# A decoder layer on eight cores: cross attention of two tiles at once in TensorE's array, small operations to GpSimd, and new instruction lists

## The edit

- Context scores: two matmuls with the 64 columns of ctx each, written to partitions 0 to 63 (first tile) and 64 to 127 (second tile) of one bank, in place of one with ctx twice. gelu and the gate then handle `[n * 64, 128]` in place of `[128, n * 128]`.
- Gated product: each tile contracts over its own 64 rows of the array, into a bank of its own; ctx is loaded into both halves of `ctx_sb`, and the zeros go.
- The variance of `unit_stats` (scaling and epsilon) goes from VectorE to GpSimd; `halves(3)` and `halves(4)` go to GpSimd too. `quant_floor` goes; `quant_scale` takes the reciprocal root in, and the output step is a step of its own.
- The sums of |w| are added over the two halves on GpSimd, and TensorE multiplies once by ones.
- `input_with_bias` goes by halves; all lists are split into finer calls and reordered.

```diff
+        def crossed(u, j):
+
+            return (place_a(u) if j == 0 else place_b(u))[:, 0:C]
...
+            for j in range(2):
+                sp.dma_start(ctx_sb[j * F:(j + 1) * F], ctx_kv).then_inc(ld_ctx, 16)
...
             def unit_rstd(k, u):
 
                 pool.wait_ge(stats_ready[k], u + 1)
+                if UNITS[u][2] == 2:
+                    link(nc.gpsimd.tensor_scalar(var[k][u][:], st[k][u][:, :, 2], 1.0 / C, LN_EPS, ALU.mult, ALU.add))
+                else:
+                    link(nc.gpsimd.tensor_scalar(var[k][u][:], mv[k][u][:, 1:2], LN_EPS, None, ALU.add))
                 nc.gpsimd.tensor_tensor(rstd[k][u][:], var[k][u][:], mhalf[:, 0:UNITS[u][2]], ALU.pow)\
                     .then_inc(rstd_ready[k], 1)
...
             def gelu(u):
                 act.wait_ge(h_psum, u + 1)
-                nc.scalar.activation(gel[u][:], place_b(u)[:, 0:UNITS[u][2] * P], ACT.Gelu, scale=root_of(u))\
+                nc.scalar.activation(gel[u][:], place_b(u)[0:UNITS[u][2] * F, 0:P], ACT.Gelu)\
                     .then_inc(gelu_ready, 1)
...
                 if n == 2:
-                    link(pair_stats(st[k][u], src[b], first))
-                    nc.vector.tensor_scalar(var[k][u][:, 0:1], st[k][u][:, 0, 2:3], C * LN_EPS, None, ALU.add)
-                    return nc.vector.tensor_scalar(var[k][u][:, 1:2], st[k][u][:, 1, 2:3], C * LN_EPS, None, ALU.add)
+                    return pair_stats(st[k][u], src[b], first)
...
             def gated(u):
                 dve.wait_ge(gelu_ready, u + 1)
-                nc.vector.scalar_tensor_tensor(gated_h[u][:], place_b(u)[:, 0:UNITS[u][2] * P], root_of(u), gel[u][:],
-                                               ALU.mult, ALU.mult).then_inc(g_ready, 1)
+                nc.vector.tensor_tensor(gated_h[u][:], place_b(u)[0:UNITS[u][2] * F, 0:P], gel[u][:], ALU.mult)\
+                    .then_inc(g_ready, 1)
...
-                nc.vector.tensor_tensor(x3[b][:, span(u), :], place_a(u).rearrange("p (i c) -> p i c", i=n),
-                                        x2[b][:, span(u), :], ALU.add).then_inc(x3_ready, 1)
+                for j, i in enumerate(tiles_of(u)):
+                    ins = nc.vector.tensor_tensor(x3[b][:, i, :], crossed(u, j), x2[b][:, i, :], ALU.add)
+                ins.then_inc(x3_ready, 1)
...
-            def quant_floor(u):
-
-                short = root_of(u) / ROOT_C
-                dve.wait_ge(rstd_ready[2], u + 1)
-                link(nc.vector.reciprocal(std[u][:], rstd[2][u][:]))
-                link(*[nc.vector.tensor_scalar(floor[u][:, j:j + 1], std[u][:, j:j + 1], QUANT_MIN / (ACT_MAX * short),
-                                               None, ALU.mult) for j in range(UNITS[u][2])])
...
                 link(nc.vector.tensor_reduce(amax[u][:], rows, AX.X, ALU.max, apply_absolute_value=True))
-                link(*[nc.vector.tensor_scalar(step[u][:, j:j + 1], amax[u][:, j:j + 1], 1.0 / ACT_MAX,
-                                               floor[u][:, j:j + 1], ALU.mult, ALU.max) for j in range(n)])
-                nc.vector.reciprocal(qinv[u][:], step[u][:]).then_inc(qinv_ready, 1)
+                dve.wait_ge(rstd_ready[2], u + 1)
+                link(*[nc.vector.tensor_scalar(step[u][:, j:j + 1], amax[u][:, j:j + 1], rstd[2][u][:, j:j + 1],
+                                               QUANT_MIN * ROOT_C, ALU.mult, ALU.max) for j in range(n)])
+                link(nc.vector.reciprocal(inv[u][:], step[u][:]))
                 for j in range(n):
-                    ins = nc.vector.tensor_scalar(qs[u][:, j:j + 1], step[u][:, j:j + 1], rstd[2][u][:, j:j + 1],
-                                                  root_of(u) / ROOT_C, ALU.mult, ALU.mult)
+                    ins = nc.vector.tensor_scalar(qinv[u][:, j:j + 1], inv[u][:, j:j + 1], rstd[2][u][:, j:j + 1], ACT_MAX,
+                                                  ALU.mult, ALU.mult)
+                ins.then_inc(qinv_ready, 1)
...
                 pe.wait_ge(consts_ready, 1)
-                pe.wait_ge(wf_abs_ready, 1)
-                products(WF_BANK[:, 0:C], [(ones[:], wf_abs[:, kc, :]) for kc in range(KC)]).then_inc(wf_psum, 1)
+                pe.wait_ge(wf_sum_ready, 1)
+                products(WF_BANK[:, 0:C], [(ones[:], wf_sum[:])]).then_inc(wf_psum, 1)
...
                 pe.wait_ge(uT1_ready, u + 1)
-                products(place_b(u)[:, 0:n * P],
-                         [(cT_sb[:, kc, b].rearrange("p t f -> p (t f)"), uT1[u][:, kc, :]) for kc in range(KC)])\
-                    .then_inc(h_psum, 1)
+                for kc in range(KC):
+                    for j in range(n):
+                        ins = mm(place_b(u)[j * F:(j + 1) * F, 0:P], cT_sb[:, kc, b * F:(b + 1) * F],
+                                 uT1[u][:, kc, j * P:(j + 1) * P], start=kc == 0, stop=kc == KC - 1)
+                ins.then_inc(h_psum, 1)
...
                 for j in range(n):
-                    ins = products(place_a(u)[:, j * C:(j + 1) * C],
-                                   [(gated_h[u][:, j * P:(j + 1) * P], ctx_sb[:, b, :])])
+                    part = slice(j * F, (j + 1) * F)
+                    ins = mm(crossed(u, j), gated_h[u][part], ctx_sb[part, b, :], start=True, stop=True)
                 ins.then_inc(o2_psum, 1)
```

More of the change, by code:

```diff
@@ L97, in build @@
         ctx_sb = sb("ctx_sb", [P, B, C], F32)
-        cT_sb = sb("cT_sb", [P, KC, B, 2, F], F32)
+        cT_sb = sb("cT_sb", [P, KC, B * F], F32)
         early_sb = sb("early_sb", [P, P + KC], F32)
@@ L285, in _, with link @@
         def _(pool):
+            done = [0]
+            def link(ins):
+                done[0] += 1
+                ins.then_inc(own_pool, 1)
+                pool.wait_ge(own_pool, done[0])
             def constants():
@@ L397, in m_high, with normalise_input @@
                         .then_inc(m_hi_ready, 1)
[L399 to L403, removed]
+            def normalise_input(b, i):
+                act.wait_ge(shift0_ready, i // 2 + 1)
+                nc.scalar.activation(xn0[b][:, i, :], xb[b][:, i, :], ACT.Identity, bias=shift0[b][:, i:i + 1],
+                                     scale=rstd0[b][:, i:i + 1]).then_inc(xn0_ready[b][i], 1)
             def value_weights_norm():
@@ L417, in weights_abs @@
                 nc.scalar.activation(wf_abs[:], wfT_sb[:], ACT.Abs).then_inc(wf_abs_ready, 1)
[L419 to L447, removed]
+            def query_hi(b, mc):
+                act.wait_ge(q_psum, KC * b + mc + 1)
+                act.wait_ge(q_bias_ready, 1)
+                nc.scalar.activation(q_hi[b][:, mc, :], bank(b, 2 + mc)[:], ACT.Identity,
+                                     bias=q_bias[:, mc:mc + 1]).then_inc(q_hi_ready, 1)
@@ new lines, in value_hi, with exps @@
+            def value_hi(b, j):
+                act.wait_ge(v_psum, NH * b + j + 1)
+                nc.scalar.activation(v_hi[b][:, 2 * j:2 * j + 2, :], bank(b, j)[:].rearrange("p (i c) -> p i c", i=2),
+                                     ACT.Copy, scale=V_SCALE).then_inc(v_hi_ready, 1)
+            def exps(b, i):
+                w = (i + 1) * P
+                act.wait_ge(ebias_ready, NH * b + i // 2 + 1)
+                nc.scalar.activation(prob[b][:, i, 0:w], score_bank(b, i)[:, 0:w], ACT.Exp,
+                                     bias=ebias[b][:, i:i + 1], scale=exp_scale[:, 0:1],
+                                     accum_out=psums[b][:, i:i + 1]).then_inc(prob_ready, 1)
@@ L449, in normalise, with prob_hi @@
+            def prob_hi(b, i):
+                w = (i + 1) * P
+                act.wait_ge(pT_psum, NT * b + i + 1)
+                nc.scalar.activation(pT_hi[b][:, i, 0:w], score_bank(b, i)[:, 0:w], ACT.Copy,
+                                     scale=P_SCALE).then_inc(pT_hi_ready, 1)
             def normalise(u):
@@ L499, in _ @@
             value_weights_hi()
-            query_hi(0)
-            value_hi(0)
-            weights_abs()
[L503 to L512, removed]
-            normalise(0)
[L514 to L517, removed]
+            query_hi(0, 0)
+            query_hi(0, 1)
+            normalise_input(1, 0)
+            value_hi(0, 0)
+            normalise_input(1, 1)
+            normalise_input(1, 2)
+            normalise_input(1, 3)
+            value_hi(0, 1)
+            weights_abs()
+            exps(0, 0)
+            exps(0, 1)
+            input_hi(1, (0,))
+            prob_hi(0, 0)
+            input_hi(1, (1,))
+            prob_hi(0, 1)
+            value_hi(1, 0)
+            exps(0, 2)
+            exps(0, 3)
+            prob_hi(0, 2)
+            prob_hi(0, 3)
+            query_hi(1, 0)
+            query_hi(1, 1)
+            value_hi(1, 1)
+            normalise(0)
+            exps(1, 0)
+            exps(1, 1)
+            prob_hi(1, 0)
+            prob_hi(1, 1)
+            exps(1, 2)
+            exps(1, 3)
             normalised_taken(0)
+            prob_hi(1, 2)
+            prob_hi(1, 3)
```

(189 more changed lines are left out.)

238 lines of the change are left out of this document (105 added, 133 removed).

## What the kernel has to compute

```python
x = x + attention(layernorm(x))        # one head, causal, q/k/v with biases
h = layernorm(x) @ ctx.T               # 512 x 64
x = x + (gelu(h) * h) @ ctx            # cross attention, gated
xh = layernorm(x) @ hadamard(256)
xq = round(xh / s) * s                 # s = max(|xh|) / 7 per row, 4 bits
x = x + xq @ ternary(w).T              # w: -1, 0, 1 times mean(|w|) per row
```

## The kernel as it stood

| What | Value |
| --- | --- |
| time, median of 3 runs | 73.11 us (72.41 to 73.11) |
| the profiled execution's own time | 72.38 us |
| its span on the core shown | 70.6 us (69.6 to 70.6 over the cores) |
| TensorE matmul busy | 61.5 us, 87% |
| VectorE busy | 55.9 us, 79% |
| ScalarE busy | 40.6 us, 57% |
| GpSimd busy | 26.3 us, 37% |
| chain that ended last | PE 59%, DVE 32%, issue 3%, ACT 2% |
| mean granted TensorE clock of the cores | 0.924 to 0.979 |

### Its profile

The page is one execution under the profiler, slowest core; times in us unless marked ns, Lnnn a source line. Parts: engine busy times, 40 slices in busy tenths (PEclk is TensorE's granted clock), DMA queues, the critical chain, the costliest instruction groups (busy, mean ns, idle before and its releaser), DMA issues.

```text
span 70.6 us, 1261 instructions; the slowest of 8 cores (69.6 to 70.6 us)
## 1 busy us (share of the span) xinstructions
PE 61.5 (87%) x407; PEld 44.1 (63%) x407; DVE 55.9 (79%) x190; ACT 40.6 (57%) x91; POOL 26.3 (37%) x37
## 2 busy tenths in 40 slices
PE   3999999999989899999999999989999956596610
PEld 1338957338846646898599898778987834373100
DVE  4000785999997499999998999998999999978650
ACT  3302446418598397254888995771295847893400
POOL 3000160003294000009700308939809195397700
PEclk9999999999999999999999999999999999555555
DMA  0977099971000000000000000000000000400362
GB/s 0 209 181 230 13 202 326 179 254 42 9 5 0 0 0 0 5 0 0 0 9 0 0 0 0 0 0 0 0 0 0 9 0 5 149 0 0 149 223 74
DMA packets 2390, 4.01 MB, mean 57 GB/s; under 512 B 272, under 2 KB 656, under 8 KB 2384
## 3 DMA queue, kind: packets, MB, share of 16 engines
q1 hardware_dynamic: 2240, 3.87, 19.4%
q10 hardware_dynamic: 144, 0.07, 0.3%
HBM read 2.88 MB, written 1.05 MB: 56 GB/s over the span
## 4 chain that ended last, share of the span: by engine, by line
PE 59%; DVE 32%; issue 3%; ACT 2%
PE bank L895 39%; PE bank L902 9%; DVE st L562 4%; PE bank L950 3%; DVE sums L764 3%; PE bank L1019 2%; DVE x L744 2%; DVE amax L780 2%; DVE q_lo L698 2%; DVE x L755 2%; DVE xT_lo L692 2%; PE bank L1070 2%; ACT qT L482 1%; DVE gated_h L749 1%; PE bank L1041 1%
## 5 line engine op out<-in xcount | busy, mean ns | idle before, releaser
L304 POOL TENSOR_TENSOR rstd<-var,mhalf 128x2 f32<-128x2 f32 (+1 forms) x10 | 6.5, 652 | 20.3 <-DVE var L616 17.1
L562 DVE BATCH_NORM_STATS2 st<-x 128x6 f32<-128x512 f32 x10 | 7.0, 697 | 5.7 <-DMA x<-in_x 5.6
L902 PE MATMUL bank<-warm 128*128 128x512 bf16 x21 | 7.7, 495 | 1.2 <-DVE warm L566 1.2
L298 POOL TENSOR_TENSOR rstd<-var,mhalf 128x2 f32<-128x2 f32 x4 | 2.9, 713 | 15.6 <-DVE var L579 15.6
L895 PE MATMUL bank<-late_sb,uT 128*128 128x128 f32 x32 | 5.2, 304 | 0.7 <-ACT uT L468 0.6
L438 ACT ACTIVATE prob<-bank,ebias,exp_scale 128x128 f32<-128x128 f32 (+3 forms) x8 | 4.9, 618 | 1.5 <-DVE ebias L717 1.5
L895 PE MATMUL bank<-v_hi,pT_hi 128*128 128x256 f16 x20 | 5.5, 273 | 0.0
L895 PE MATMUL bank<-v_lo,pT_hi 128*128 128x256 f16 x20 | 5.5, 273 | 0.0
L895 PE MATMUL bank<-v_hi,pT_lo 128*128 128x256 f16 x20 | 5.5, 273 | 0.0
L895 PEld LDWEIGHTS bank<-late_sb,uT 128*128 128x128 f32 x32 | 4.4, 207 | 1.7 <-issue 1.7
L902 PEld LDWEIGHTS bank<-warm 128*128 128x128 bf16 x21 | 2.6, 129 | 3.9 <-issue 2.5
(11 more groups left out here) (126 smaller groups left out, 170.5 us busy)
## 6 DMA issues: line engine op xcount, KB each, us to landing
x<-in_x SPq DMA_DIRECT2D x4, 256.0 KB, 5.2
out_y<-yout SPq DMA_DIRECT2D x3, 256.0 KB, 2.4
late_sb<-in_late SPq DMA_DIRECT2D x1, 320.0 KB, 6.3
wk_sb<-in_wk SPq DMA_DIRECT2D x1, 256.0 KB, 3.2
wq_sb<-in_wq SPq DMA_DIRECT2D x1, 256.0 KB, 4.1
wvT_sb<-in_wvT SPq DMA_DIRECT2D x1, 256.0 KB, 3.0
wfT_sb<-in_wffnT SPq DMA_DIRECT2D x1, 256.0 KB, 7.1
cT_sb<-in_ctxT SPq DMA_DIRECT2D x1, 256.0 KB, 7.5
```

The lines of the kernel that those rows point to most:

```text
L298: nc.gpsimd.tensor_tensor(rstd0[b][:, tiles], var0[b][:, tiles], mhalf[:, tiles], ALU.pow)\
L304: nc.gpsimd.tensor_tensor(rstd[k][u][:], var[k][u][:], mhalf[:, 0:UNITS[u][2]], ALU.pow)\
L562: return nc.vector.bn_stats(dst.rearrange("p i s -> p (i s)"), src[:, first:first + 2, :].rearrange("p i c -> p c i"))
L902: mm(WF_BANK[:], warm[:, 0:P], warm[:], start=True, stop=True)
```

## Timing with the edit

Faster: a run takes 3.8% less time than it did.

The changed kernel takes 69.94 us (median of 4 runs, 69.82 to 70.39); the kernel before took 72.81 us in the same comparison. The ratio is 0.962, with a 95% interval of 0.9545 to 0.9694: 2.9 us, or 3.8%, faster. All eight cores gain: their spans go from 69.6 to 70.6 us down to 67.2 to 68.2 us. A few executions of some kernels were slower as a whole, with the cores of one die at a lower granted clock; the times, ranges and ratios of this text leave them out.

A forecast was written before the change was run, and what follows sets the result against it. From 40 us on TensorE and VectorE together were taken to bound the kernel. Terms -1.2 (TensorE), -2 (VectorE), +1.3 (GpSimd) and -0.3 (lists) were summed to about 2 us less than 73.1: 71.1 us, range 69.4 to 73.0.

The forecast's parts named there:

- TensorE: the two-tile forms halved, 1.2 us on the path: Cross attention's scores and gated product: two tiles side by side halve them, some 3.2 us less, about 1.2 on the path.
- VectorE: 2 us from the operations that leave the saturated stretch: Single-tile sums, floor, reciprocal and small variance operations leave VectorE: net some 3.5 us, about 2 in the saturated stretch.
- GpSimd: 1.3 us given back: Variances (about 0.6 us each) ahead of powers, and moved additions: some 7 us more GpSimd work, returning about 1.3 us.
- The lists: 0.3 us, in the middle third only: Reordered lists of the middle third, where TensorE is full, give only the halved ternary sums, some 0.3 us.
- The other side: GpSimd holds back late statistics and output additions, TensorE falls to half clock: 74.3 us; chance of over 1% slower 0.17.

## Review

### Why the prediction was right, and where its sum was not

The forecast was 71.1 us, about 2 us less than before; 69.94 were measured, 2.9 less. The direction held, and so did one of the four terms; the three others did not. That the total came near is in part luck: the sum had the small work and the lists far too small (0.7 and 0.3 us against 4.5 and 2.6), and it had none of the overlap between the parts, which works the other way.

**What the gain is.** It is the gain of three parts that need one another, with the small operations moved off VectorE as the largest. Each put back alone into the changed kernel costs: the small work 4.5 us (74.48), the order of all lists 2.6 us (72.5), the cross attention by tiles of the array 1.1 us (71.03). They don't add up to 2.9, since the parts are worth little alone. The new cross attention alone on the kernel before gave 0.4%; together with the small work, in the old order, it gave 0.75%; together with the new order, but with the old small work, the kernel was 2% slower than before. The new lists let TensorE do the transposes and scores of three units in one run, and that pays only if VectorE and GpSimd deliver these units in time: with GpSimd's list alone in the old order TensorE stood idle for 2.73 us ahead of this run, and the kernel took 74.86 us.

**TensorE: the two-tile forms halved, 1.2 us on the path.** The amount on the path held: with the old cross attention alone put back the kernel took 71.03 us, 1.1 more (0.7 by its ratio to the kernel before). The halving did not: a unit's gated product went from 1.10 to 0.70 us and its scores from 1.03 to 0.66, to 0.64 of what they were.

**VectorE: 2 us from the operations that leave the saturated stretch.** Right in mechanism, mis-sized. VectorE's busy time fell by 4.1 us, where the prediction had 3.5 net. That 3.5 is not the sum of its own terms either: those with a price in it come to 2.5, and with the reciprocals (0.8 us) and the two other variance lines (0.8 and 0.6), which it named without one, to 4.7. The larger miss is the share that reaches the end. The prediction let 2 of 3.5 us count. With all of the small work back VectorE was busy for 4.8 us more and the kernel took 4.5 more. With the four sums and differences of single tiles alone back, 2.1 us of VectorE's time, it took 72.32 us, 2.4 more: the first two stand in front of the statistics and scales of other units in VectorE's list, so nothing hides them. Half of these 2.1 us is a collision with GpSimd. A pair takes 0.49 us when it has SBUF to itself and 1.57 when it overlaps GpSimd's additions; the mean of 541 ns in the trace before mixed the two.

**GpSimd: 1.3 us given back.** Its grounds failed. The variance was put at 0.6 us because the power takes 0.7; it took 0.19 to 0.22. GpSimd got 5.0 us more work, not 7. What GpSimd gives back on the path was not measured by itself; with it the small work was worth 4.5 us under the new lists, against the 0.7 net (2 less 1.3) of the prediction.

**The lists: 0.3 us, in the middle third only.** This step failed worst. The order was worth 2.6 us: with the order of before on all engines and all else as changed the kernel took 72.5 us. With the order of before only up to the last scores of self attention, about the first half of the span, it took 71.04, so 1.1 us belongs to that half and 1.5 to what is behind it. The prediction looked only at the middle third, where TensorE's records fill the stretch, and gave the rest nothing for its order, though four engines wait on one another there. The terms as written, -1.2 -2 +1.3 -0.3, come to 2.2 us less, that is 70.9; the forecast rounded them to 2.

**The other side.** The prediction named as its strongest danger that GpSimd in order holds back late statistics, TensorE waits and falls to half clock, at 74.3 us. It did not come; the new GpSimd list takes the statistics of the first single tile ahead of the first unit's additions. The run with GpSimd's list alone in the old order shows that the danger was real: 74.86 us, TensorE idle for 2.73 us, and then a granted clock of 0.57 to 0.74 on six cores in 48:52 us. Nor does the clock explain the gain. On the profiled core before it was 0.50 in 60:64 us, but on six of the eight cores it was 1.00 there, and those ended at 69.6 to 70.4 us, against 70.3 and 70.6 of the two at 0.50. In the changed kernel it is 0.70 to 1.00 in 60:64, so not better on the whole, and all eight cores end by 68.2 us.

What stays open: which of the variances, the quantisation floor and the ternary sums carries the rest of the small work's price. Of the 2.1 us beyond the four sums and differences, an estimated 1 us is a second collision of a pair with GpSimd, on the three slowest cores only (1.44 us in place of 0.49). Open too is through which tile the first half of the lists gains its 1.1 us, and what the small work or the lists would give alone on the kernel before.

### What to carry to other kernels

When work is moved between engines, order the lists again in the same change, GpSimd's first of all: with the three other lists new, leaving this one in its old order cost 4.9 us, more than the whole change gained. Read the minimum, the median and the maximum of a VectorE group and not its mean. If the maximum is several times the minimum and GpSimd is at work then, the operation costs what it takes beside GpSimd: here 2.1 us for four that take 1.0 at their shortest. A saving on a full engine (here 1.1 us in TensorE) shows only after its full neighbour has been relieved: 0.3 us without.

### What the runs showed of the hardware that was not expected

- An fp32 addition of 128x128 on VectorE with both inputs in SBUF takes 0.28 us, and up to 1.3 us beside a GpSimd operation on SBUF; a 128x256 addition 0.42 us, and 0.90 to 1.36 beside GpSimd's. In one execution a pair of the smaller ones took 1.44 us on the three cores where GpSimd's multiplication had started first, and 0.49 on the five where the pair had.
- On GpSimd a `tensor_scalar` of 128x2 takes 191 ns, while a power of the same size takes 697.
- Two fp32 products of 64 rows each, in the two halves of the array and into two banks, take 0.70 us for a pair that took 1.10 as full ones padded with zeros. With 64 columns each the pair takes 0.66 us in place of 1.03. A product without a partner in the other half takes 0.62 us, before 0.61.
- After the same 2.73 us wait of TensorE two cores kept the full clock and six did not; the difference in span was 1.6 to 2.7 us. The price of this wait differed from core to core, and the slowest core sets the kernel's time.
